# Graph layer on one core: destination ids loaded a block ahead, h stored in pieces, the test of order later on ScalarE

## Chip, cores and metric

The kernel runs on one core of one Trainium2 chip. The metric is the device time of one execution in microseconds (us). The engines are TensorE (PE; PEld is its weight load), VectorE (DVE), ScalarE (ACT), GpSimd (POOL) and SyncE (SP), which here only issues DMAs. Each engine runs its own program in order and waits on semaphores.

## What is computed

A graph layer with 6250 nodes, 206250 edges sorted by destination, and 96 values per node and edge:

```python
h = jnp.maximum(_layernorm(x, axis=-1), 0.0)
m = h[src] + edge_attr
aggr = jax.ops.segment_sum(m, dst, num_segments=N_NODES)
hidden = jax.nn.relu(aggr @ W1 + b1)
mlp_out = hidden @ W2 + b2
out = (1.0 + eps[0]) * h + mlp_out
x = x + out
```

## The kernel before, in words

The nodes lie in 49 tiles of 128. Blocks 0 to 44 (`NM` = 45) are worked one after another in the main loop; the last four tiles (`GATHERED` = 4) are fetched row by row beside it and are attached to blocks 14, 24, 34 and 42 (`ATTACHED`, line 37).

**One block of the main loop.** The sum of h over the sources of a block's edges is made by matrix products: from the packed source and destination keys VectorE compares four chunks of one-hot matrices (`chunk`, line 773: `z` and `lo_hot`), PE multiplies them in eight octets of eight products into `oct_ps` (`octet`, line 1074), ScalarE copies each octet out as counts `adj` (`read_octet`, line 920), and during the next block PE multiplies `adj` with h, which lies in SBUF in two fp16 halves (`hl`; `sum_slots`, line 1087). The edge values are added by a second product: `edges` with one-hot columns `hot` (`sum_edges`, line 1080), which VectorE makes from the destination ids (`edge_hots`, line 762) and ScalarE widens (`next_hots`). In block b, the sums of edges stand behind octet 2; VectorE makes the columns of block b + 1 behind its chunk 1. `hidden` and `project` are the two small layers, `finish` (line 780) adds the residual and makes the output tile.

**Keys and windows.** The keys of two blocks lie in one window of `packed_keys` in DRAM. POOL fetches windows by an indirect DMA (`fetch`, line 493), VectorE picks the one for two blocks ahead in every even block between chunk 0 and chunk 1 (`pick`, line 676; in block b it is window b/2 + 1, so in block 6 window 4), and PE turns it behind octet 2 (`next_keys`). There are three buffers; POOL fetches windows 0 to 3 in the start-up (lines 502 to 515). The next ones stand in the loop of gathers: POOL waits for `h_stored`, then for `gather_in` of the gathered block, and in front of the gather numbered i it fetches a window where `i * FETCH_PER >= (fetched - WINS - 1) * FETCH_EVERY` (lines 516 to 524). Window 4 comes in front of the gather i = 0.

**SP's queue.** `load(b)` (line 373) reads for each of four groups the start of the edges from a table into a register (`value_load`) and issues two DMAs, the destination ids (line 377) and the edges (line 378, 432 KB). Three buffers (`TURN`): blocks 0 to 2 at once, block b when the edges of block b - 3 are summed (`edges_done`). Behind block 3's load SP stores h to DRAM in two DMAs (lines 410, 412), behind block 5's it loads the first gathered block (`load_gathered`, lines 385 to 387, three DMAs for each of four groups), behind block 12's the second, and from block 7 on one output tile for each block (line 392).

**Gathers.** POOL adds rows of h from DRAM to the gathered edges with 36 indirect DMAs for each gathered block (line 528), held back to three in 4.33 blocks from `ROWS_FROM` on.

**Shared memory at the start.** `h_sb` lies over both gathered buffers, as do the destination ids `D` (in buffer 0) and source ids `S` (in buffer 1) from which the keys are packed. POOL writes the differences of neighbouring destinations (`steps`, line 500) into the memory of `lo_hot`; ScalarE sums the falls among them (line 950) ahead of the 49 rows of h (line 957), PE adds them up behind block 0 (line 1211), and VectorE keeps the result in block 2 (`keep_sorted`, line 741; where the edges are not in order, a slow path behind the main loop works the output again). The residual `x + (1 + eps) h` is made by VectorE from `h_sb` at the ends of blocks 2 to 8, first rows 36 to 48, then six rows at a time (`residual`, line 733), since the gathered loads write over h.

Of the kernel before, what the change touches and what calls it, by code (L numbers as in the profile page):

```python
# [35 lines left out]
GATHERED = 4  # L36
ATTACHED = (14, 24, 34, 42)
TAIL_CUTS = (8, 18, 34)
FETCH_EVERY = 23
FETCH_PER = 3  # L40
ROWS_FROM = 4
ROWS_EVERY = 13
# [3 lines left out]
DEVIATION_AT = (15, 24)  # L46
RES_FIRST = 36
RES_ROWS = 6


def build(nc, x, src, dst, edge, w1, b1, w2, b2, eps, out):
# [9 lines left out]
    MPAIRS = -(-NM // 2)  # L61
    GE = P * GT
    ELAST = E - GE
    GCOLS = PAIRS * 2 * GROUPS
# [22 lines left out]
    with ExitStack() as ctx:  # L87
# [18 lines left out]
        dst_sb = [sb(f"dst{k}", [P, GROUPS, GT], I32) for k in range(TURN)]  # L106
        gather_home = sb("gathered_edges", [P, 2, GROUPS, GT, C])
        gathered = [gather_home[:, k, :, :, :] for k in range(2)]
        gather_dst = [sb(f"gather_dst{k}", [P, GROUPS, GT], I32) for k in range(2)]
# [14 lines left out]

        h_sb = gather_home[:, :, :, :, :].rearrange("p k g t c -> p (k g t c)")[:, 0:NT * C].rearrange("p (t c) -> p t c", c=C)
        packed_lo = adj_home[:, :, :, :].rearrange("p k h n -> p (k h n)")[:, 0:4 * DW].rearrange("p (e four) -> p e four", four=4)[:, :, 2:4]
# [3 lines left out]
        S = scratch[1][:, 0:DW]  # L130
        steps = lo_home[0:DP + 1, :, :, :].rearrange("p k t n -> p (k t n)").bitcast(I32)[:, 0:DW]
        S_lo = scratch[1][:, DW:2 * DW]
# [193 lines left out]
        THIRDS = [slice(0, 16), slice(16, 32), slice(32, NT)]  # L326
        RES = [(RES_FIRST, NT)] + [(t, t + RES_ROWS) for t in range(0, RES_FIRST, RES_ROWS)]

# [12 lines left out]
        def gathered_buffer(j):  # L341
            return (j + 1) % 2

        def edge_rows(b):
            return edges[b % TURN]
# [4 lines left out]
        def _(sp):  # L350
# [21 lines left out]

            def load(b):
                k = b % TURN
                for g in range(GROUPS):
                    e0 = sp.value_load(e_tab[0:1, b * GROUPS + g:b * GROUPS + g + 1], min_val=0, max_val=ELAST)  # L376
                    sp.dma_start(dst_sb[k][:, g, :], dst[bass.ds(e0, GE)].rearrange("(p t) -> p t", t=GT)).then_inc(ids_in[k], 16)  # L377
                    sp.dma_start(edge_rows(b)[:, g, :, :], edge[bass.ds(e0, GE), :].rearrange("(p t) c -> p t c", t=GT)).then_inc(edges_in[k], 16)  # L378

            def load_gathered(j):  # L380
                k = gathered_buffer(j)
                for g in range(GROUPS):
                    at = (NM + j) * GROUPS + g
                    e0 = sp.value_load(e_tab[0:1, at:at + 1], min_val=0, max_val=ELAST)
                    sp.dma_start(gather_src[k][:, g, :], src[bass.ds(e0, GE)].rearrange("(p t) -> p t", t=GT)).then_inc(gather_in[k], 16)
                    sp.dma_start(gathered[k][:, g, :, :], edge[bass.ds(e0, GE), :].rearrange("(p t) c -> p t c", t=GT)).then_inc(gather_in[k], 16)  # L386
                    sp.dma_start(gather_dst[k][:, g, :], dst[bass.ds(e0, GE)].rearrange("(p t) -> p t", t=GT)).then_inc(gather_ids_in[k], 16)

            def store(b):
# [9 lines left out]

            sp.wait_ge(tab_ready, 1)  # L400
            load(0)
            load(1)
            load(2)
            sp.wait_ge(tab_ready, SPLITS)
            for b in range(TURN, NM):
                sp.wait_ge(edges_done, b - TURN + 1)
                load(b)
                if b == TURN:
                    sp.wait_ge(h_ready, 1)
                    sp.dma_start(h_dram[0:HALF * P, :].rearrange("(t p) c -> p t c", p=P), h_sb[:, 0:HALF, :]).then_inc(h_stored, 16)  # L410
                    sp.wait_ge(h_ready, 2)
                    sp.dma_start(h_dram[HALF * P:NT * P, :].rearrange("(t p) c -> p t c", p=P), h_sb[:, HALF:NT, :]).then_inc(h_stored, 16)
                if b == TURN + 2:
                    sp.wait_ge(h_stored, 32)
                    sp.wait_ge(res_ready, 1)
                    load_gathered(0)
                if b == TURN + 2 + len(RES):
                    sp.wait_ge(res_ready, len(RES))
                    load_gathered(1)
                if attached(b - TURN - 1) is not None and attached(b - TURN - 1) + 2 < GATHERED:  # L420
                    j = attached(b - TURN - 1)
                    sp.wait_ge(gather_summed, j + 1)
                    load_gathered(j + 2)
                if b >= STORE_LAG:
                    store(b - STORE_LAG)
                if attached(b - STORE_LAG) is not None:
                    store_gathered(attached(b - STORE_LAG))
# [45 lines left out]
        def _(pool):  # L473
# [41 lines left out]
            fetch(WINS)  # L515
            pool.wait_ge(h_stored, 32)
            for j in range(GATHERED):
                k = gathered_buffer(j)
                pool.wait_ge(gather_in[k], (j // 2 + 1) * (2 * 16 * GROUPS))
                for g in range(GROUPS):  # L520
                    for t in range(GT):
                        if ((j * GROUPS + g) * GT + t) * FETCH_PER >= (fetched - WINS - 1) * FETCH_EVERY and fetched < MPAIRS:
                            fetch(fetched)
                            fetched += 1
# [48 lines left out]
        def _(v):  # L573
# [206 lines left out]
            def finish(b):  # L780
                v.wait_ge(out_done, b + 1)
                if b < RES_FIRST:
                    v.wait_ge(res_ready, 2 + b // RES_ROWS)
                if b >= OBS:
# [19 lines left out]
            def finish_gathered(j):  # L804
                v.wait_ge(gather_out_done, j + 1)
                if j >= 1:
                    v.wait_ge(gather_stored, 16 * j)
                nc.vector.tensor_tensor(gather_ob[:, :], x_sb[:, NM + j, :], mlp_ps[:, GATHERED_OUT_AT:GATHERED_OUT_AT + C], ALU.add).then_inc(gather_out_ready, 1)

            for b in range(NM):  # L810
                if b == 1:
                    low_part(0)
                v.wait_ge(key_read, b // 2 + 1)
                if b == 0:
                    v.wait_ge(falls_ready, 1)
                chunk(b, 0)
                if b == 0:
                    normal(2)
                if b == 2:
                    keep_sorted()  # L820
                if b % 2 == 0 and b // 2 + 1 < MPAIRS:
# [20 lines left out]
                if 2 <= b < 2 + len(RES):  # L842
                    residual(b - 2)
            passes_needed()
            finish(NM - 4)
# [61 lines left out]
        def _(act):  # L907
# [39 lines left out]
            deviation(0)  # L947
            act.wait_ge(falls_clear, 1)
            act.wait_ge(steps_ready, 1)
            nc.scalar.activation(steps.bitcast(F32), steps, ACT.Relu, scale=-1.0, accum_out=falls[:, 0:1]).then_inc(falls_ready, 1)  # L950
            for t in range(NT):
# [34 lines left out]
            for b in range(NM):  # L986
# [25 lines left out]
                if b == 0:  # L1012
                    next_hots(1)
            for n in range(NM - 2, NM):
                next_turned(n)
                next_relu(n)
# [30 lines left out]
        def _(pe):  # L1047
# [103 lines left out]
            for b in range(NM):  # L1151
                here, behind = attached(b), attached(b - 1)
                for o in range(OCTS):
# [43 lines left out]
                    if b >= 1 and SLOTS_AFTER[o]:  # L1197
# [9 lines left out]
                        if SLOT_CUTS[o + 1] == NT:  # L1207
                            last.then_inc(agg_done, 1)
                if b == 0:
                    pe.wait_ge(falls_ready, 1)  # L1210
# [71 lines left out]
```

## Time and profile before

| what | value |
|---|---|
| time, median of 3 runs | 523.73 us (521.65 to 524.36) |
| the profiled execution's own time | 523.54 us |
| its span (first to last instruction) | 521.7 us |
| PE busy | 471.3 us (90%), 9174 products |
| DVE busy | 483.0 us (93%) |
| ACT busy | 414.5 us (79%) |
| POOL busy | 302.8 us (58%) |
| mean granted TensorE clock | 0.994 |

The profile is one execution; the time lies 1.8 us above its span. Busy shares are means over the whole span, with a start-up of about 40 us in which PE does little. In the timeline a row is start, duration, engine (SPq is the queue of DMAs that SP issues), line, operation, output<-input, count of merged instructions, and in brackets the idle time in front of it with what ended it.

### The profile page before, as it was taken

What the parts mean: (1) busy time and instruction counts of PE and PEld (TensorE: products, weight loads), DVE (VectorE), ACT (ScalarE), POOL (GpSimd) and SP (SyncE); (2) the same over time, 40 slices, a digit from 0 to 9 for tenths busy, and PEclk for the clock granted to TensorE, in tenths of its full rate; (3) what the DMA queues carried; (4) which work ended last, traced back from release to release, by engine and by line L of the source; (5) the groups of instructions that cost most, each with busy time, mean ns of one, the idle gap of its engine ahead of it and who ended that gap; (6) DMA issues with size and microseconds to landing.
All of it is one profiled execution on the core that took longest, in us unless ns stands there. A gap on an engine that the chain in (4) does not pass through costs nothing.

```text
span 521.7 us, 22553 instructions
## 1 busy us (share of the span) xinstructions
PE 471.3 (90%) x9174; PEld 449.4 (86%) x9174; DVE 483.0 (93%) x727; ACT 414.5 (79%) x637; POOL 302.8 (58%) x188
## 2 busy tenths in 40 slices
PE   0425999899999999999999999999999999999995
PEld 0315989899998999999999999999899999998994
DVE  7999999899998999889999999899999999999870
ACT  0798888588888778888888888888787888886871
POOL 1420000888888888888888888888888881000000
PEclk9999999899999999999999999999999999999998
DMA  8668988989799978999888889999888887765000
GB/s 232 223 214 256 282 239 241 274 232 240 187 252 239 292 182 215 248 236 282 235 207 224 186 210 238 273 265 225 208 209 202 206 213 187 193 204 147 6 10 20
DMA packets 96900, 110.01 MB, mean 211 GB/s; under 512 B 68934, under 2 KB 70586, under 8 KB 96664
## 3 DMA queue, kind: packets, MB, share of 16 engines
q1 hardware_dynamic: 74888, 98.39, 63.8%
q0 software_dynamic: 21904, 10.13, 15.4%
q8 instruction: 74, 1.21, 0.9%
q14 instruction: 34, 0.28, 0.2%
HBM read 102.00 MB, written 6.48 MB: 208 GB/s over the span
## 4 chain that ended last, share of the span: by engine, by line
PE 73%; SPq 7%; DVE 6%; ACT 6%; issue 5%; DMA 2%; DVEq 0%; ACTq 0%
PE agg_ps L1089 28%; PE oct_ps L1077 21%; PE agg_ps L1083 13%; PE key_ps L1101 5%; PE mlp_ps L1106 4%; ACT gathered_edges L957 2%; ACT adj L921 2%; DMA dst<-in_dst 1%; SPq L376 1%; DVE lo_hot L599 1%; SPq L378 1%; PE key_ps L1094 1%; SPq L386 1%; SPq L377 1%; DVE hot L606 1%
## 5 line engine op out<-in xcount | busy, mean ns | idle before, releaser
L921 ACT ACTIVATE adj<-oct_ps 128x784 f16<-128x784 f32 x360 | 299.6, 865 | 76.7 <-PE oct_ps L1077 71.2
L528 POOL DMA_INDIRECT gathered_edges<-h_rows,gather_src x144 | 263.5, 1830 | 44.2 <-issue 43.6
L1089 PE MATMUL agg_ps<-hl,adj 128*128 128x192 f16 x2205 | 233.3, 246 | 0.2 <-ACT adj L921 0.2
L599 DVE TENSOR_TENSOR lo_hot<-iota_z,key 128x2048 f16<-128x2048 f16 x180 | 219.3, 1218 | 0.0
L1077 PE MATMUL oct_ps<-z,lo_hot 128*128 128x98 f16 x2880 | 191.6, 209 | 13.7 <-DVE lo_hot L599 6.6
L1077 PEld LDWEIGHTS oct_ps<-z,lo_hot 128*128 128x128 f16 x2880 | 165.2, 99 | 16.8 <-issue 9.5
L1089 PEld LDWEIGHTS agg_ps<-hl,adj 128*128 128x128 f16 x2205 | 174.1, 98 | 2.4 <-ACT adj L921 0.5
L599 DVE TENSOR_TENSOR z<-z_marks,key 128x1568 f16<-128x1568 f16 x180 | 174.3, 968 | 0.2 <-PE oct_ps L1077 0.2
L1083 PE MATMUL agg_ps<-edges,hot 128*32 128x96 f32 x3240 | 78.0, 251 | 2.3 <-DVE hot L752 2.3
L1083 PEld LDWEIGHTS agg_ps<-edges,hot 128*32 128x32 f32 x3240 | 68.3, 112 | 7.7 <-DVE hot L752 2.6
L490 POOL DMA_INDIRECT win<-packed_keys,row_i x23 | 31.3, 1359 | 67.7 <-DMA gathered_edges<-in_edge_attr 60.3
L984 ACT ACTIVATE hot<-hot 128x1152 f32<-128x1152 f16 x44 | 51.4, 1169 | 1.7 <-PE agg_ps L1083 1.6
L599 DVE TENSOR_TENSOR hot<-iota_z,rel 128x1152 f16<-128x1152 f16 x44 | 33.3, 758 | 1.5
L1101 PE MATMUL key_ps<-aggT,w_sb 96*96 96x128 f32 x180 | 30.5, 292 | 2.2 <-issue 0.9
L934 ACT ACTIVATE hid<-key_ps,b_sb 96x128 f32<-96x128 f32 x90 | 27.2, 354 | 2.2 <-PE mlp_ps L1106 1.5
L1101 PEld LDWEIGHTS key_ps<-aggT,w_sb 96*96 96x96 f32 x180 | 21.3, 164 | 8.9 <-ACT key L909 2.9
L796 DVE TENSOR_REDUCE agg<-agg_ps 128x96 f32<-128x192 f32 x45 | 15.9, 354 | 13.3 <-PE agg_ps L1089 13.2
L1106 PE MATMUL mlp_ps<-w_sb,hid 97*128 97x96 f32 (+1 forms) x180 | 26.9, 272 | 0.7 <-ACT hid L934 0.7
L1106 PEld LDWEIGHTS mlp_ps<-w_sb,hid 97*128 97x128 f32 (+1 forms) x180 | 24.1, 194 | 0.9 <-ACT hid L934 0.9
L957 ACT ACTIVATE gathered_edges<-x_sb,shift,rstd 128x96 f32<-128x96 f32 x49 | 17.9, 453 | 0.6 <-DVE shift L623 0.6
L1094 PE MATMUL key_ps<-ident,agg 128*96 128x128 f32 x45 | 12.6, 280 | 5.4 <-issue 2.7
L786 DVE TENSOR_TENSOR ob<-x_sb,mlp_ps 128x96 f32<-128x96 f32 x45 | 11.2, 248 | 6.8 <-PE mlp_ps L1106 6.8
(145 smaller groups left out, 186.8 us busy)
## 6 DMA issues: line engine op xcount, KB each, us to landing
edges<-in_edge_attr SPq DMA_DIRECT2D x180, 432.0 KB
gathered_edges<-in_edge_attr SPq DMA_DIRECT2D x16, 432.0 KB
dst<-in_dst SPq DMA_DIRECT2D x180, 4.5 KB
gathered_edges<-h_rows,gather_src POOLq DMA_INDIRECT x144
out<-ob SPq DMA_DIRECT2D x45, 48.0 KB
packed_keys<-adj SPq DMA_DIRECT2D x1, 1632.0 KB, 5.9
h_rows<-gathered_edges SPq DMA_DIRECT2D x1, 1200.0 KB, 12.9
h_rows<-gathered_edges SPq DMA_DIRECT2D x1, 1152.0 KB, 8.4
```

The lines of the kernel that those rows point to most:

```text
L490: nc.gpsimd.indirect_dma_start(out=to[:, :, :].rearrange("p e two -> p (e two)"), out_offset=None, in_=keys_dram, in_offset=bass.IndirectO ...
L528: nc.gpsimd.indirect_dma_start(out=gathered[k][:, g, t, :], out_offset=None, in_=h_dram, in_offset=bass.IndirectOffsetOnAxis(ap=gather_src ...
L599: return nc.vector.tensor_tensor(out.rearrange("p t (w two) -> p t w two", two=2), marks[0:out.shape[0], 0:width].rearrange("p (o w two) - ...
L921: return nc.scalar.activation(adj[k][:, :, 2 * OCT * o:2 * OCT * (o + 1)].rearrange("p h (t q) -> p t h q", q=2), oct_ps[:, o % 2, :].rear ...
L934: last = nc.scalar.activation(to[0:C, j, :], key_ps[0:C, at + P * j:at + P * (j + 1)], ACT.Relu, bias=b1_sb[:, j:j + 1])
L957: last = nc.scalar.activation(h_sb[:, t, :], x_sb[:, t, :], ACT.Relu, bias=shift[:, t:t + 1], scale=rstd[:, t:t + 1])
L984: nc.scalar.activation(hot[b % 2][:, :, :], hot16[:, :, :], ACT.Copy).then_inc(hot_ready, 1)
L1077: last = nc.tensor.matmul(oct_ps[:, o % 2, P * t:P * t + ZW], lo_hot[o // 2][:, at, :], z[o // 2][:, at, :], start=True, stop=True)
L1083: last = nc.tensor.matmul(sums[GROUP * g:GROUP * (g + 1), :], hots[:, g * GT + t, :], rows[:, g, t, :], start=fresh and t == 0, stop=False ...
L1089: last = nc.tensor.matmul(agg_ps[buf][:, 0:2 * C], adj[buf][:, h, :], hl[:, h, :], start=False, stop=(h == NT - 1), skip_group_check=True)
L1101: last = nc.tensor.matmul(key_ps[0:C, at + P * j:at + P * (j + 1)], w1_sb[:, j, :], turned_sums[:, :], start=True, stop=True)
L1106: last = nc.tensor.matmul(mlp_ps[:, at:at + C], hidden_values[0:C + 1 - j, j, :], w2_sb[0:C + 1 - j, j, :], start=(j == 0), stop=(j == H - 1))
```

## The change

Destination ids and edges are loaded in two passes, the ids one block further ahead, each pass with its own register loads. The gathered home grows from 72 to 85 rows, so that `h_sb` lies over buffer 1 and new memory and leaves buffer 0 free; the gathered blocks change buffers. h is stored in five pieces of ten rows (the last of nine), one behind each of the edge loads of blocks 3 to 7. The first gathered load moves from block 5's turn in SP's loop to block 8's, the second from block 12's to block 16's. The first two gathered blocks are attached to blocks 16 and 26, gathers start two blocks later, and windows behind the fourth are fetched one step of the schedule earlier. The residual is made in 16 pieces (15 of three rows, one of four) at the ends of blocks 2 to 17. The test of order (`steps` now in buffer 0) moves on ScalarE from ahead of h to behind block 1's octets, PE's sum of it from block 0 to block 1, and `keep_sorted` to the end of block 2; VectorE's wait for the test ahead of its first chunk goes.

```diff
 GATHERED = 4
-ATTACHED = (14, 24, 34, 42)
+ATTACHED = (16, 26, 34, 42)
 TAIL_CUTS = (8, 18, 34)
...
 FETCH_PER = 3
-ROWS_FROM = 4
+ROWS_FROM = 6
 ROWS_EVERY = 13
...
 DEVIATION_AT = (15, 24)
-RES_FIRST = 36
-RES_ROWS = 6
+H_ROWS = 10
+RES_ROWS = 3
 
...
     GE = P * GT
+    H_PIECES = -(-NT // H_ROWS)
+    GATHER_ROWS = GROUPS * GT
+    assert NT >= GATHER_ROWS and GATHER_ROWS % RES_ROWS == 0
     ELAST = E - GE
...
         dst_sb = [sb(f"dst{k}", [P, GROUPS, GT], I32) for k in range(TURN)]
-        gather_home = sb("gathered_edges", [P, 2, GROUPS, GT, C])
-        gathered = [gather_home[:, k, :, :, :] for k in range(2)]
+        gather_home = sb("gathered_edges", [P, GATHER_ROWS + NT, C])
+        gathered = [gather_home[:, GATHER_ROWS * k:GATHER_ROWS * (k + 1), :].rearrange("p (g t) c -> p g t c", t=GT) for k in range(2)]
         gather_dst = [sb(f"gather_dst{k}", [P, GROUPS, GT], I32) for k in range(2)]
...
 
-        h_sb = gather_home[:, :, :, :, :].rearrange("p k g t c -> p (k g t c)")[:, 0:NT * C].rearrange("p (t c) -> p t c", c=C)
+        h_sb = gather_home[:, GATHER_ROWS:GATHER_ROWS + NT, :]
         packed_lo = adj_home[:, :, :, :].rearrange("p k h n -> p (k h n)")[:, 0:4 * DW].rearrange("p (e four) -> p e four", four=4)[:, :, 2:4]
...
         S = scratch[1][:, 0:DW]
-        steps = lo_home[0:DP + 1, :, :, :].rearrange("p k t n -> p (k t n)").bitcast(I32)[:, 0:DW]
+        steps = scratch[0][0:DP + 1, DW + 1:2 * DW + 1]
         S_lo = scratch[1][:, DW:2 * DW]
...
         THIRDS = [slice(0, 16), slice(16, 32), slice(32, NT)]
-        RES = [(RES_FIRST, NT)] + [(t, t + RES_ROWS) for t in range(0, RES_FIRST, RES_ROWS)]
+        RES_SHARED = GATHER_ROWS // RES_ROWS
+        RES = [(t, t + RES_ROWS) for t in range(0, GATHER_ROWS, RES_ROWS)] + [(NM, NT)] + [(t, min(t + RES_ROWS, NM)) for t in range(GATHER_ROWS, NM, RES_ROWS)]
+        assert 2 + RES_SHARED < ATTACHED[0] + 3
 
...
         def gathered_buffer(j):
-            return (j + 1) % 2
+            return j % 2
 
...
 
-            def load(b):
+            def load_ids(b):
                 k = b % TURN
...
                     sp.dma_start(dst_sb[k][:, g, :], dst[bass.ds(e0, GE)].rearrange("(p t) -> p t", t=GT)).then_inc(ids_in[k], 16)
+
+            def load_edges(b):
+                k = b % TURN
+                for g in range(GROUPS):
+                    e0 = sp.value_load(e_tab[0:1, b * GROUPS + g:b * GROUPS + g + 1], min_val=0, max_val=ELAST)
                     sp.dma_start(edge_rows(b)[:, g, :, :], edge[bass.ds(e0, GE), :].rearrange("(p t) c -> p t c", t=GT)).then_inc(edges_in[k], 16)
...
 
+            def store_h(piece):
+                t0, t1 = H_ROWS * piece, min(H_ROWS * (piece + 1), NT)
+                sp.wait_ge(h_ready, 1 if t1 <= HALF else 2)
+                sp.dma_start(h_dram[t0 * P:t1 * P, :].rearrange("(t p) c -> p t c", p=P), h_sb[:, t0:t1, :]).then_inc(h_stored, 16)
+
             def store(b):
...
             sp.wait_ge(tab_ready, 1)
-            load(0)
-            load(1)
-            load(2)
+            for b in range(TURN):
+                load_ids(b)
+                load_edges(b)
             sp.wait_ge(tab_ready, SPLITS)
+            sp.wait_ge(gather_hot, 1)
+            load_ids(TURN)
             for b in range(TURN, NM):
+                if b + 1 < NM:
+                    sp.wait_ge(narrow_ready, b - TURN + 1)
+                    load_ids(b + 1)
                 sp.wait_ge(edges_done, b - TURN + 1)
-                load(b)
-                if b == TURN:
-                    sp.wait_ge(h_ready, 1)
-                    sp.dma_start(h_dram[0:HALF * P, :].rearrange("(t p) c -> p t c", p=P), h_sb[:, 0:HALF, :]).then_inc(h_stored, 16)
-                    sp.wait_ge(h_ready, 2)
-                    sp.dma_start(h_dram[HALF * P:NT * P, :].rearrange("(t p) c -> p t c", p=P), h_sb[:, HALF:NT, :]).then_inc(h_stored, 16)
-                if b == TURN + 2:
-                    sp.wait_ge(h_stored, 32)
-                    sp.wait_ge(res_ready, 1)
+                load_edges(b)
+                if TURN <= b < TURN + H_PIECES:
+                    store_h(b - TURN)
+                if b == TURN + 5:
+                    sp.wait_ge(words_ready, 1)
+                    sp.wait_ge(falls_ready, 1)
                     load_gathered(0)
-                if b == TURN + 2 + len(RES):
-                    sp.wait_ge(res_ready, len(RES))
+                if b == TURN + 1 + RES_SHARED:
+                    sp.wait_ge(h_stored, 16 * H_PIECES)
+                    sp.wait_ge(res_ready, RES_SHARED)
                     load_gathered(1)
...
             fetch(WINS)
-            pool.wait_ge(h_stored, 32)
+            pool.wait_ge(h_stored, 16 * H_PIECES)
             for j in range(GATHERED):
...
                     for t in range(GT):
-                        if ((j * GROUPS + g) * GT + t) * FETCH_PER >= (fetched - WINS - 1) * FETCH_EVERY and fetched < MPAIRS:
+                        if ((j * GROUPS + g) * GT + t) * FETCH_PER >= (fetched - WINS - 2) * FETCH_EVERY and fetched < MPAIRS:
                             fetch(fetched)
...
                 v.wait_ge(out_done, b + 1)
-                if b < RES_FIRST:
-                    v.wait_ge(res_ready, 2 + b // RES_ROWS)
+                v.wait_ge(res_ready, b // RES_ROWS + (1 if b < GATHER_ROWS else 2))
                 if b >= OBS:
...
                 v.wait_ge(gather_out_done, j + 1)
+                v.wait_ge(res_ready, RES_SHARED + 1)
                 if j >= 1:
...
                 v.wait_ge(key_read, b // 2 + 1)
-                if b == 0:
-                    v.wait_ge(falls_ready, 1)
                 chunk(b, 0)
...
                     normal(2)
-                if b == 2:
-                    keep_sorted()
                 if b % 2 == 0 and b // 2 + 1 < MPAIRS:
...
                     residual(b - 2)
+                if b == 2:
+                    keep_sorted()
             passes_needed()
...
             deviation(0)
-            act.wait_ge(falls_clear, 1)
-            act.wait_ge(steps_ready, 1)
-            nc.scalar.activation(steps.bitcast(F32), steps, ACT.Relu, scale=-1.0, accum_out=falls[:, 0:1]).then_inc(falls_ready, 1)
             for t in range(NT):
...
                     next_hots(1)
+                if b == 1:
+                    act.wait_ge(falls_clear, 1)
+                    act.wait_ge(steps_ready, 1)
+                    nc.scalar.activation(steps.bitcast(F32), steps, ACT.Relu, scale=-1.0, accum_out=falls[:, 0:1]).then_inc(falls_ready, 1)
             for n in range(NM - 2, NM):
...
                             last.then_inc(agg_done, 1)
-                if b == 0:
+                if b == 1:
                     pe.wait_ge(falls_ready, 1)
```

## Rows read from the trace of the kernel before

**Rows 1.** Stretches of the span: us, busy time by engine, granted clock, DMA share, GB/s
```profile
200.00:300.00 100.00, 99.54 (x2012) 95.90 (x2010) 95.93 (x126) 84.33 (x128) 85.67 (x48) 1.00 0.91 229
```

**Rows 2.** Timeline of PE, edge sums of blocks 7 and 8: start, us, line, operation
```profile
119.15 1.69 PE L1083 MATMUL agg_ps<-edges,hot 128*32 128x96 f32 x72
...
129.03 1.69 PE L1083 MATMUL agg_ps<-edges,hot 128*32 128x96 f32 x72
```

**Rows 3.** Waits of VectorE from 100 to 500 us: total, times, longest
```profile
DVE rel L766 <- DMA dst<-in_dst: 6.1, 4, 2.2
```

**Rows 4.** Chain that ended last: edge sums three blocks apart
```profile
303.21 1.67 PE agg_ps L1083 x72
...
334.59 1.62 PE agg_ps L1083 x72
```

**Rows 5.** Timeline of POOL: windows 3 and 4, idle time before in brackets
```profile
29.55 1.02 POOL L490 DMA_INDIRECT win<-packed_keys,row_i  x1 [0.17 <-issue]
...
90.89 4.32 POOL L490 DMA_INDIRECT win<-packed_keys,row_i  x1 [60.33 <-DMA gathered_edges<-in_edge_attr]
```

**Rows 6.** Timeline of VectorE in block 6: the pick, chunk 1's second comparison
```profile
104.26 0.27 DVE L680 TENSOR_SCALAR keyT<-win,base 128x128 f16<-128x128 int32 x1
...
105.34 1.21 DVE L599 TENSOR_TENSOR lo_hot<-iota_z,key 128x2048 f16<-128x2048 f16 x1
```

**Rows 7.** Timeline of PE: edge sums of block 5, octet 2 of block 6
```profile
97.81 2.18 PE L1083 MATMUL agg_ps<-edges,hot 128*32 128x96 f32 x72
...
108.59 0.52 PE L1077 MATMUL oct_ps<-z,lo_hot 128*128 128x98 f16 x8
```

**Rows 8.** Timeline of SP's queue: loads, a store of h, the first gathered load
```profile
28.64 0.37 SPq L377 DMA_DIRECT2D dst<-in_dst  x1
...
49.29 0.33 SPq L377 DMA_DIRECT2D dst<-in_dst  x1
...
49.82 0.33 SPq L378 DMA_DIRECT2D edges<-in_edge_attr  x1
...
50.89 0.33 SPq L377 DMA_DIRECT2D dst<-in_dst  x1
...
54.98 0.43 SPq L410 DMA_DIRECT2D h_rows<-gathered_edges  x1
...
79.07 0.33 SPq L385 DMA_DIRECT2D gather_src<-in_src  x1
...
79.59 0.33 SPq L386 DMA_DIRECT2D gathered_edges<-in_edge_attr  x1
...
80.03 0.37 SPq L387 DMA_DIRECT2D gather_dst<-in_dst  x1
...
81.13 0.44 SPq L385 DMA_DIRECT2D gather_src<-in_src  x1
...
85.89 0.33 SPq L386 DMA_DIRECT2D gathered_edges<-in_edge_attr  x1
```

**Rows 9.** DMA issues: count, median us from issue to landing
```profile
group_ids<-in_dst,group_row_i POOLq DMA_INDIRECT x2, 2.5
```

**Rows 10.** Timeline of ScalarE: the test, h rows, octets 6 and 7 of block 1
```profile
20.15 1.55 ACT L950 ACTIVATE lo_hot<-lo_hot 127x1632 f32<-127x1632 int32 x1
...
28.20 2.97 ACT L957 ACTIVATE gathered_edges<-x_sb,shift,rstd 128x96 f32<-128x96 f32 x8 [0.58 <-DVE shift L623]
...
60.92 1.62 ACT L921 ACTIVATE adj<-oct_ps 128x784 f16<-128x784 f32 x2 [0.15 <-PE oct_ps L1077]
```

**Rows 11.** The line of the residual: shortest, median, longest ns, and its shapes
```profile
L738 DVE SCALAR_TENSOR_TENSOR x_sb<-gathered_edges,eps_sb,x_sb x7: 805/812/1512, 68.4 to 132.4; 128x576 f32<-128x576 f32 x6, 128x1248 f32<-128x1248 f32 x1
```

**Rows 12.** Stretches around block 5's sums, columns as in the first group
```profile
95.00:97.60 2.60, 0.60 (x13) 0.48 (x10) 1.53 (x5) 1.55 (x2) 1.99 (x3) 1.00 0.90 276
...
97.60:102.00 4.40, 4.40 (x85) 3.99 (x86) 4.40 (x5) 1.33 (x2) 3.79 (x3) 0.64 0.96 276
```

**Rows 13.** Timeline of SP's queue: one edge load in the middle of the run
```profile
274.98 1.78 SPq L378 DMA_DIRECT2D edges<-in_edge_attr  x1
```

## Prediction, made before the changed kernel was built or run

> **What bounds the kernel now.** I read the stretches first, then single engines around block 6, then SP's queue from its first load on. In the long middle the matrix engine is never idle: PE is busy 99.54 of 100 us at full clock [rows 1], and two edge sums in a row start 9.88 us apart [rows 2]. A block costs 9.88 us of PE, and only what keeps PE waiting lengthens the run. One such thing is in sight: VectorE sat idle for destination ids that had not landed, 6.1 us in four places after 100 us [rows 3], and PE felt part of it (three blocks took 31.38 us from 303.21 to 334.59 where 29.64 was due, so 1.74 lost [rows 4]).
>
> The start is what the change reorders, so three chains there matter. POOL issued window 3 at 29.55, then sat 60.33 us until the edges of the first gathered block had landed, and only then issued window 4, at 90.89 [rows 5]: in its program that fetch stands behind the wait on that load. VectorE's pick of window 4 stood ready for it at 104.26, in block 6, between chunks 0 and 1; chunk 1 was made by 106.56 [rows 6], and PE took octet 2 of block 6, the first that needs it, at 108.59 [rows 7]. The window was thus issued 13.4 us before its use. SP's queue feeds all this: a block's load is four pairs of DMAs, each pair behind a register load from the table, one pair per 1.60 us (50.89 less 49.29). Its two halves: the second DMA comes 0.53 after the first, the next pair's first, with the register load ahead of it, 1.07 after that. So a DMA takes 0.53 us, a register load 0.54, and a DMA with one of its own 1.07 [rows 8].
>
> **The change part by part.**
>
> *The gathered load moves from block 5's turn in SP's loop to block 8's.* It is issued behind the edges of block 8, and those wait for the edge sums of block 5 to be done. Window 4 stays behind this load on POOL, and it is still picked in block 6. So VectorE stops in block 6 until SP has come that far, with chunk 1 of block 6 and all of its later work behind it, and PE stops at octet 2.
>
> *Ids and edges of a block are loaded in two passes, each with its own register loads.* A block's 8 DMAs take 8 x 1.07 = 8.56 us of SP instead of 6.4, and with one output store (0.48) 9.04 of the 9.88. Up to the gathered load SP issues blocks 0 to 2 in both kinds (24), ids of block 3 (4), then six turns of 8 (ids 4 to 9, edges 3 to 8): 76 DMAs at 1.07. The first starts at 28.64 as before, the last 75 x 1.07 = 80.3 later, 108.9. Five h stores and one output store at 0.48 (0.43 for the one at 54.98 and some hundredths between) make it 111.8. The sums of block 5 ended at 97.81 + 2.18 = 99.99 [rows 7], so SP does not wait for them: it is late by its own issuing.
>
> *When window 4 comes.* The gathered load's first DMA starts 1.07 later, 112.9, its rows of three stand 2.06 apart, and the edges of the last row come at 112.9 + 3 x 2.06 + 0.52 = 119.6. Pushing back by full queues comes on top: the first 12 pairs took 20.65 us for 19.2, 7% more, and all 24 pairs with both h stores 50.4 us for 39.4, 11 us more [rows 8]. Over these 91 us that is 0 to 11; the new order sends the same bytes more slowly, so I take half of the 7%, 3.2. Landing: the last edges were issued at 85.89 and POOL went on at 90.59 (90.89 less its 0.30 of issue), 4.7 us. Window 4's own issue took 4.32 there, 1.02 for window 3 [rows 5], and another indirect fetch of the start lands 2.5 us after its issue begins [rows 9], so with an issue like window 3's about 1.4 behind the end of it; between 2.4 and 5.7 I take 4.0, the middle. So 119.6 + 3.2 + 4.7 + 0.3 + 4.0 = 131.8 for the pick, and 2.3 more for pick and chunk 1: PE gets octet 2 at 134.1 instead of 108.59. **That is +25.5 us**, bounds +20.7 (no pushing back, short issue) to +35.0.
>
> *What of the rest lies under this wait.* ScalarE's test of order took 1.55 us ahead of h [rows 10]. Its removal gains nothing: ScalarE sat 0.58 before the h rows at 28.20 for VectorE's shift, and would sit longer. In its new place it stands behind the reading of block 1's last two octets, which took 1.62 to 62.54, and PE waits for it before block 2: one reading (0.81) and the test with the fetch of its sum (about 1.8), 2.6 us of PE at most. Both places, the first edge sums, whose edges now come about 2 us later, and the h pieces lie before octet 2 of block 6, where PE waits over 20 us anyway, and none is on SP's chain. If that cover goes, the test costs up to 2.6. The two gathered buffers in exchanged order, the five h pieces in place of two stores (SP's part of them is in the sum above) and the moved keep test are nothing for the same reason.
>
> *After block 6.* Ids a block ahead take the four waits away: between 0 and 6.1, by the share that PE felt of the longest (1.74 of 2.2) at most 4.8 [rows 3, 4]; I take -4. The residual in 16 pieces for 7: 1.51 us for 13 rows and 0.81 for 6 [rows 11] give 0.10 a row and 0.21 a piece, so 9 pieces more are +1.9 of VectorE, which has lost its lead over PE; I take +1.5, bounds 0 and 1.9. PE's clock: after an idle of 2.00 us ahead of 97.6 the stretch from there to 102 was granted 0.64 on average, so part of it at 1.2 GHz [rows 12], and its sums took 2.18 for 1.69 [rows 2, 7]; with the matmuls behind, that one event cost about 1.7. After 25 us of idle it comes again, with VectorE pacing PE: 0 to 1.7, I take +0.5. The Trainium skill (TensorE: Matmul & The Clock Gate, Part 1) says that the throttled clock is the default and that activity releases it; by that rule every resumption after so long a stop starts slow, and the sum would be 1.2 us higher with the full 1.7. The one resumption in this trace agrees with it.
>
> Gathers start two blocks later, but for blocks 16 and 26 instead of 14 and 24: the first has ten blocks of room where it had nine, so 0. Sum: 25.5 - 4 + 1.5 + 0.5 = +23.5 us on the profiled execution's own 523.54, which is 0.2 under the median shown: **547.0 us**.
>
> **Rivals.**
>
> *SP is not late.* If register loads cost little where they come without a second DMA, SP would reach block 8's edges as block 5's sums end, at 99.99. Then edges of block 8 to 104.3, gathered edges issued by 111.5, landed 116.2, window 120.5, octet 2 at 122.8: +14.2, with the rest 12.2, 536. For it: nothing in the rows; against it: 1.07 is equal in both halves of a load and 1.10 before gathered rows. This is the least that the order of the code allows.
>
> *SP becomes the bound for the rest too.* With 9.04 of 9.88 it has 0.84 to spare a block. Edges of a block are due 3 x 9.88 - 1.69 = 28 us after the sums three blocks before, and land 4.3 + 0.3 + 4.7 = 9.3 after them: slack 18.7. Three later gathered loads cost 4 x 2.06 = 8.2 each, 24.7, mostly regained at 0.84 a block. But one pushed-back DMA as at 274.98 (1.78 for 0.33 [rows 13]) in every block makes the turn 10.5: 0.6 x 33 blocks + 24.7 - 18.7 = up to 26 us more; in every second block, some 3. Middle 15: 562. For it: DMA pushes back in many blocks before; against it: spreading ids between edges gives queues time.
>
> *The window is in time after all, faster.* Its place is POOL's wait ahead of window 4: it decides if the gathered edges' last DMA is issued by 106.3 - 4.0 - 0.3 - 4.7 = 97.3 (VectorE was 2.0 ahead of PE). SP's wait on block 5's sums ends only at 99.99, so this needs that wait passed earlier than the code allows, or window 4 issued ahead of the load, and I see neither. Then only the id waits and residual count: -6.1 + 1.9, 519.3.
>
> **How the numbers follow.** Forecast 547, chance 0.68; SP not late 0.12 (536); SP bound throughout 0.16 (562); window in time 0.02 (519); 0.02 for partial mixtures near no change. The range takes in the first three, from 536 to 566: the bounds of the big term (-4.8, +9.5) give 542 to 556, the rivals the ends. A measurement of this kernel tells about 0.5% (2.6 us) from no change; beyond it slower has 0.96, faster 0.02, same 0.02.
>
> **What would show it.** In the profile after: window 4 issued by POOL near 128, behind the gathered edges; VectorE idle by over 20 us before the key pick in block 6; PE idle as long before octet 2, with the granted clock at half behind it; SP's DMAs 1.07 apart without a wait from 28.6 to 120; no VectorE wait on destination ids afterwards; blocks of 9.9 later. It is wrong if window 4 lands before VectorE asks for it, if SP waits for block 5's sums (536), or if edge sums wait on edges later on (562).

## The result and the profile after

The changed kernel takes 558.37 us (median of 10 runs) and the kernel before 524.18 (10 runs beside them): ratio 1.062, 95% interval 1.058 to 1.067. The profiled execution took 556.98 us with a span of 555.1, 33.4 us more than the span before. The forecast was 547.0 with a range of 536 to 566. Ratios here and below leave out executions that were clearly slower than the others of the same kernel; medians take in all.

The page first: busy time by engine, then PE's busy tenths and the granted clock in 40 slices.

```profile
PE 471.8 (85%) x9174; PEld 450.0 (81%) x9174; DVE 484.5 (87%) x736; ACT 414.3 (75%) x637; POOL 310.5 (56%) x188
...
PE   1416899600999999999999999999999999999994
...
PEclk9999899855799999999999999999999999999998
```

PE does the work of before in the same busy time. The 33 us are one hole, in slices 8 and 9 (counted from 0), with the granted clock at half (1.2 of 2.4 GHz) in it and just behind it. Nothing else of that size differs.

POOL's timeline, with window 4 and the first gather:

```profile
29.06 1.02 POOL L508 DMA_INDIRECT win<-packed_keys,row_i  x1 [0.17 <-issue]
134.37 0.95 POOL L508 DMA_INDIRECT win<-packed_keys,row_i  x1 [104.29 <-DMA gathered_edges<-in_edge_attr]
144.69 1.66 POOL L546 DMA_INDIRECT gathered_edges<-h_rows,gather_src  x1 [9.37 <-PE agg_ps L1100]
```

Window 4 is issued at 134.37 instead of 90.89 [rows 5], behind the same landing. VectorE's timeline at the pick:

```profile
100.31 1.22 DVE L617 TENSOR_TENSOR lo_hot<-iota_z,key 128x2048 f16<-128x2048 f16 x1
137.17 0.29 DVE L698 TENSOR_SCALAR keyT<-win,base 128x128 f16<-128x128 int32 x1 [35.64 <-DMA win<-packed_keys,row_i]
138.26 1.22 DVE L617 TENSOR_TENSOR lo_hot<-iota_z,key 128x2048 f16<-128x2048 f16 x1
```

It finished chunk 0 of block 6 at 101.5, 2.8 us earlier than before (the pick followed at 104.26 there [rows 6]), and sat 35.64 us for the window. PE's timeline: the last work of block 5, octet 2 of block 6, the edge sums of blocks 6 and 7.

```profile
105.63 0.33 PE L1106 MATMUL agg_ps<-hl,adj 128*128 128x192 f16 x2
139.53 0.83 PE L1094 MATMUL oct_ps<-z,lo_hot 128*128 128x98 f16 x8 [33.58 <-DVE lo_hot L617]
...
141.28 3.11 PE L1100 MATMUL agg_ps<-edges,hot 128*32 128x96 f32 x72
...
152.99 1.69 PE L1100 MATMUL agg_ps<-edges,hot 128*32 128x96 f32 x72
```

Octet 2 starts 30.9 us later than before [rows 7]. The granted clock around it, by stretches (columns as in [rows 1]):

```profile
105.90:139.50 33.60, 0.06 (x1) 0.00 (x0) 2.33 (x4) 0.75 (x1) 0.95 (x1) 0.53 0.63 181
139.50:145.80 6.30, 5.95 (x91) 5.18 (x92) 6.27 (x10) 2.66 (x4) 1.11 (x1) 0.52 0.06 6
145.80:160.00 14.20, 14.20 (x269) 13.91 (x269) 13.75 (x19) 12.02 (x19) 12.37 (x7) 1.00 0.75 203
```

From octet 2 to octet 3 PE needs 6.27 us (139.53 to 145.80), almost all of it busy, and the edge sums take 3.11 us instead of 1.69 [rows 2]: half clock. So block 7's sums stand 33.8 us behind those of before [rows 2]. Then the blocks go at the old pace. The chain shows block 28's sums, which stood at 334.59 before [rows 4], 32.4 behind:

```profile
366.95 1.67 PE agg_ps L1100 x72
```

SP's queue is what window 4 waited for (merged rows: four DMAs of a pass in one):

```profile
28.17 3.59 SPq L382 DMA_DIRECT2D dst<-in_dst  x4
...
69.11 4.71 SPq L382 DMA_DIRECT2D dst<-in_dst  x4
74.58 3.65 SPq L388 DMA_DIRECT2D edges<-in_edge_attr  x4
78.28 0.44 SPq L402 DMA_DIRECT2D h_rows<-gathered_edges  x1
...
110.60 1.97 SPq L407 DMA_DIRECT2D out<-ob  x1
...
122.95 0.34 SPq L395 DMA_DIRECT2D gather_src<-in_src  x1
...
129.68 0.33 SPq L396 DMA_DIRECT2D gathered_edges<-in_edge_attr  x1
```

SP issues from 28 us to 130 without one wait and reaches the gathered load 25 us after block 5's sums ended (96.62 + 1.69 = 98.3). The first gathered load's last edges go out at 129.68, against 85.89 before [rows 8].

### The profile page after: what moved, and what is told of

Same layout as the page of the kernel before. It is cut to its first block, busy times and chain, and to the rows that moved or that the text cites. A ratio compares the mean times of both kernels' runs of the same rounds, so it can differ in the third digit from the quotient of the medians.

```text
span 555.1 us, 23106 instructions
## 1 busy us (share of the span) xinstructions
PE 471.8 (85%) x9174; PEld 450.0 (81%) x9174; DVE 484.5 (87%) x736; ACT 414.3 (75%) x637; POOL 310.5 (56%) x188
## 4 chain that ended last, share of the span: by engine, by line
PE 61%; SPq 21%; issue 7%; DVE 4%; DMA 3%; ACT 3%; DVEq 0%; ACTq 0%; POOLq 0%
PE agg_ps L1106 24%; PE oct_ps L1094 17%; PE agg_ps L1100 12%; SPq L381 5%; SPq L382 5%; PE key_ps L1118 4%; SPq L387 4%; SPq L388 4%; PE mlp_ps L1123 3%; ACT adj L937 2%; DMA edges<-in_edge_attr 1%; DVE hot L624 1%; PE key_ps L1111 1%; DVE lo_hot L617 1%; DMA gathered_edges<-in_edge_attr 1%
## 5 line engine op out<-in xcount | busy, mean ns | idle before, releaser
L546 POOL DMA_INDIRECT gathered_edges<-h_rows,gather_src x144 | 271.3, 1884 | 53.0 <-issue 43.0
L1094 PEld LDWEIGHTS oct_ps<-z,lo_hot 128*128 128x128 f16 x2880 | 165.2, 99 | 48.4 <-DVE lo_hot L617 33.8
L1100 PE MATMUL agg_ps<-edges,hot 128*32 128x96 f32 x3240 | 79.3, 253 | 5.0 <-DMA edges<-in_edge_attr 4.9
L1100 PEld LDWEIGHTS agg_ps<-edges,hot 128*32 128x32 f32 x3240 | 69.5, 113 | 10.9 <-issue 6.9
L698 DVE TENSOR_SCALAR keyT<-win,base 128x128 f16<-128x128 int32 x23 | 7.0, 303 | 35.7 <-DMA win<-packed_keys,row_i 35.6
L617 DVE TENSOR_TENSOR hot<-iota_z,rel 128x1152 f16<-128x1152 f16 x44 | 33.4, 758 | 1.5
```

The source lines that it names most:

```text
L546: nc.gpsimd.indirect_dma_start(out=gathered[k][:, g, t, :], out_offset=None, in_=h_dram, in_offset=bass.IndirectOffsetOnAxis(ap=gather_src ...
L617: return nc.vector.tensor_tensor(out.rearrange("p t (w two) -> p t w two", two=2), marks[0:out.shape[0], 0:width].rearrange("p (o w two) - ...
L1094: last = nc.tensor.matmul(oct_ps[:, o % 2, P * t:P * t + ZW], lo_hot[o // 2][:, at, :], z[o // 2][:, at, :], start=True, stop=True)
L1100: last = nc.tensor.matmul(sums[GROUP * g:GROUP * (g + 1), :], hots[:, g * GT + t, :], rows[:, g, t, :], start=fresh and t == 0, stop=False ...
```

## The experiments

All times are medians beside runs of the kernel before on the same chip (523.8 to 524.9). The theory: window 4, which VectorE needs in block 6, is held by POOL behind the gathered load that moved three turns later, and SP reaches that turn late by its own issuing. Rivals: SP's turn or its order is a bound by itself, or another part of the change makes the wait.

**E1, the changed kernel with window 4 fetched ahead of POOL's waits.**

```diff
-            fetched = WINS + 1
+            fetched = WINS + 2
             fetch(WINS)
+            fetch(WINS + 1)
```

> The changed kernel with one line more: POOL fetches window 4 right behind window 3, ahead of its waits on the h stores and the first gathered load. Theory (windows wait behind that load): the wait before the pick in block 6 is gone, and the same wait comes back in block 8 for window 5, now issued when the gathered edges have landed (near 134); octet 2 of block 8 near 139.5 instead of 128.4, so about 535, range 531 to 542. Rival (the load turn of SP itself is the bound, the window only shows it): edge sums wait instead and the time stays over 550.

546.3 us, ratio 1.040 (1.032 to 1.047): 12 faster than the changed kernel, but above the range given. POOL's timeline, windows 4 and 5, and VectorE's wait:

```profile
37.38 1.33 POOL L508 DMA_INDIRECT win<-packed_keys,row_i  x1 [7.24 <-PE key_ps L1090]
133.68 0.94 POOL L508 DMA_INDIRECT win<-packed_keys,row_i  x1 [94.97 <-DMA gathered_edges<-in_edge_attr]
```

```profile
DVE keyT L699 <- DMA win<-packed_keys,row_i: 18.6, 2, 14.6
```

Block 6's wait is gone (its sums are 2.4 us earlier than in the kernel before), and the wait comes back in block 8, whose sums are 11.5 later, as the theory said. What it had not counted follows: window 6 is late too (the second of the two waits), and the gathers, begun at 134.93, end 3.7 us late for block 16.

**E2, windows 4 and 5 ahead** (the same with one more `fetch`).

> As the run before, with window 5 fetched ahead of the waits as well. Theory: no wait for a window is left; the gathers still start near 134 and SP is still late, so edges of block 9 come about 6 us late and the gathers for block 16 just in time: 529, range 524 to 535. Rival (SP's turn is the bound): over 545, with PE waiting on edges before sums in blocks 6 to 10.

545.2 us, ratio 1.039 (1.035 to 1.043), above the range and at the rival's time. No wait in blocks 6 and 8 is left. The waits table names what takes their place:

```profile
DVE keyT L700 <- DMA win<-packed_keys,row_i: 10.6, 1, 10.6
```

```profile
PE agg_ps L1102 <- DMA edges<-in_edge_attr: 11.0, 3, 5.4
...
PE agg_ps L1102 <- DMA gathered_edges<-h_rows,gather_src: 4.2, 1, 4.2
```

Window 6, fetched eight gathers after the late start, holds VectorE in block 10; block 9 waits 5.4 us for edges, block 16 for gathers. So behind the one wait stood others of the same cause, and also the rival's: edges come late from SP, though in block 9 and not all through blocks 6 to 10.

**E3, one pass with one register load for a pair** (the loads of before; all else changed).

```diff
...
-                if b + 1 < NM:
-                    sp.wait_ge(narrow_ready, b - TURN + 1)
-                    load_ids(b + 1)
                 sp.wait_ge(edges_done, b - TURN + 1)
-                load_edges(b)
+                load(b)
```

> The changed kernel with ids and edges of a block loaded in one pass with one register load for a pair, as before; all else as changed. Theory (SP is late by its own issuing, and that is half of the wait): SP waits for the sums of block 5, the gathered edges are issued by 112 instead of 130, window 4 is picked near 121, octet 2 of block 6 comes near 123.5: 541, range 536 to 547, and VectorE waits on ids again. Rival (the double register loads are hidden by the wait on block 5's sums anyway): 553 to 560 as the changed kernel.

541.6 us, ratio 1.035 (1.031 to 1.039): as forecast. **E11** leaves the two passes and keeps in `starts` the register that the ids pass has loaded:

```diff
...
-                    e0 = sp.value_load(e_tab[0:1, b * GROUPS + g:b * GROUPS + g + 1], min_val=0, max_val=ELAST)
-                    sp.dma_start(edge_rows(b)[:, g, :, :], edge[bass.ds(e0, GE), :].rearrange("(p t) c -> p t c", t=GT)).then_inc(edges_in[k], 16)
+                    sp.dma_start(edge_rows(b)[:, g, :, :], edge[bass.ds(starts.pop((b, g)), GE), :].rearrange("(p t) c -> p t c", t=GT)).then_inc(edges_in[k], 16)
```

> The changed kernel, two passes and all, with only the register of a group kept from ids to edges, so 4 register loads a turn instead of 8. Theory (the register loads make SP late): the gathered load comes right behind the sums of block 5, window 4 near 118 to 121 instead of 134, as with one pass: 540, range 535 to 546. Rival (the order of two passes makes SP late, not the register loads): 553 to 560.

538.4 us, ratio 1.025 (1.019 to 1.031). **E4** is the kernel before with only the gathered load moved, and with it the attached blocks, the start of the gathers and the window steps:

```diff
-ATTACHED = (14, 24, 34, 42)
+ATTACHED = (16, 26, 34, 42)
...
-ROWS_FROM = 4
+ROWS_FROM = 6
...
-                if b == TURN + 2:
+                if b == TURN + 5:
...
-                        if ((j * GROUPS + g) * GT + t) * FETCH_PER >= (fetched - WINS - 1) * FETCH_EVERY and fetched < MPAIRS:
+                        if ((j * GROUPS + g) * GT + t) * FETCH_PER >= (fetched - WINS - 2) * FETCH_EVERY and fetched < MPAIRS:
```

> The kernel before with only the first gathered load moved from block 5's turn to block 8's, and with it the attached blocks (16, 26), the start of the gathers and the window steps as in the change; ids, h stores and the test of order as before. Theory: this one move makes the wait in block 6 by itself; SP waits for the sums of block 5 (100), octet 2 of block 6 near 125: 541, range 536 to 548. Rival (the wait comes from h in pieces or from the ids ahead): 521 to 527.

538.7 us, ratio 1.030 (1.026 to 1.034). All three times lie within the ranges expected. In all three, window 4 comes at nearly the same time. POOL's timelines of E3, E11 and E4:

```profile
117.51 0.95 POOL L497 DMA_INDIRECT win<-packed_keys,row_i  x1 [87.61 <-DMA gathered_edges<-in_edge_attr]
```

```profile
116.98 0.95 POOL L509 DMA_INDIRECT win<-packed_keys,row_i  x1 [86.83 <-DMA gathered_edges<-in_edge_attr]
```

```profile
118.28 0.95 POOL L490 DMA_INDIRECT win<-packed_keys,row_i  x1 [88.05 <-DMA gathered_edges<-in_edge_attr]
```

So the move alone costs 15 us, in the kernel before as well, and the four extra register loads of a turn the other 17 to 20; that the passes are two costs nothing (E11 has both and is no slower than E3).

**E10, the changed kernel with the test of order back ahead of h.**

```diff
             deviation(0)
+            act.wait_ge(falls_clear, 1)
+            act.wait_ge(steps_ready, 1)
+            nc.scalar.activation(steps.bitcast(F32), steps, ACT.Relu, scale=-1.0, accum_out=falls[:, 0:1]).then_inc(falls_ready, 1)
             for t in range(NT):
...
-                if b == 1:
-                    act.wait_ge(falls_clear, 1)
-                    act.wait_ge(steps_ready, 1)
-                    nc.scalar.activation(steps.bitcast(F32), steps, ACT.Relu, scale=-1.0, accum_out=falls[:, 0:1]).then_inc(falls_ready, 1)
...
-                if b == 1:
+                if b == 0:
                     pe.wait_ge(falls_ready, 1)
```

> The changed kernel with only the test of order back ahead of h. Theory: both places lie ahead of the wait for window 4, whose end SP's queue sets, so nothing changes: 558, range 554 to 562, the pick of window 4 again near 137 and VectorE's wait some 3 us longer. Rival (the early blocks set SP's time, and the test's 3 us show): 553 to 555.

558.8 us, ratio 1.065 (1.058 to 1.071), the changed kernel's own. VectorE's pick of window 4 again:

```profile
136.51 0.29 DVE L698 TENSOR_SCALAR keyT<-win,base 128x128 f16<-128x128 int32 x1 [36.49 <-DMA win<-packed_keys,row_i]
```

VectorE's wait is 0.85 longer, where some 3 was expected, and the time stays. So what the test costs ahead of the wait does not move its end.

**E5 to E9 take the wait away** and ask what the other parts are worth: windows 4 and 5 ahead as in E2, and the first gathered load at block 5's turn again (into the buffer that h leaves free).

```diff
-                if b == TURN + 5:
+                if b == TURN + 2:
```

E5 is just that.

> The changed kernel with windows 4 and 5 fetched ahead of POOL's waits and the first gathered load back at block 5's turn (into the buffer that h leaves free). Theory: no wait for windows or gathers is left, but SP is still late by its double register loads: the load put in 8.3 us earlier pushes edges of block 6 to about 112, some 5 us late, and later gathered loads cost 1 to 3 more: 530, range 525 to 536. Rival (with the gathered load early nothing of the wait is left and the ids ahead pay): 516 to 522.

545.5 us, ratio 1.041 (1.034 to 1.047): far above. PE's waits in E5:

```profile
PE agg_ps L1102 <- DMA edges<-in_edge_attr: 13.7, 4, 5.2
```

With the gathered load early, SP's late turns reach PE as late edges. The h pieces cost something here too: POOL started the gathers only when the last piece of h was stored, at 124.53 where the kernel before started at 95.52, and PE waited 3.5 us for them at block 16.

```profile
124.53 2.09 POOL L548 DMA_INDIRECT gathered_edges<-h_rows,gather_src  x1 [55.23 <-DMA h_rows<-gathered_edges]
```

E6 adds E11's kept registers.

> As the run before, and the register with the start of a group is kept from the ids of a block to its edges one turn later, so a turn has 4 register loads instead of 8, and SP's turn takes 6.4 us again. Theory: SP is not late, no edges or windows are waited for, VectorE no longer waits for ids (6.1 us after 100 and 1.7 before): 520, range 515 to 525. Rival (ids ahead gain nothing, what they save comes back in other waits): 523 to 527.

525.6 us (12 runs), ratio 1.000 (0.996 to 1.004): the kernel before's time, above the theory's range and within the rival's. Against E5 the register loads are 20 us once more, but the ids ahead win nothing, though VectorE has no wait for ids left. E7 is E6 with the test in front, edited as in E10.

> As the run with kept registers, and the test of order back on ScalarE ahead of h and PE's sum of it behind block 0, so that only this part of the change is undone. Theory (its removal ahead of h gained nothing, its new place costs PE 2.6 us before block 2 that VectorE's pace mostly hides): equal to that run within 0.5, or up to 1 faster. Rival (ScalarE starts h earlier without it and the whole start gains 1.7): 1.5 to 2 slower than that run.

521.7 us (12 runs), ratio 0.992 (0.988 to 0.996): 3 to 4 faster than E6 (with a ratio interval that just clears E6's) and 0.8% faster than the kernel before, the one version clear of both. The expectation missed. PE's timelines, E6 and then E7, the first line of E6 being the sum of the test, the others the edge sums of block 2:

```profile
64.45 0.38 PE L1231 MATMUL mlp_ps<-falls,ones 127*128 127x1 f32 x2 [1.77 <-ACT gathered_edges L1033]
...
67.08 1.69 PE L1103 MATMUL agg_ps<-edges,hot 128*32 128x96 f32 x72
```

```profile
63.88 1.69 PE L1102 MATMUL agg_ps<-edges,hot 128*32 128x96 f32 x72
```

E6 is 3.2 us later there, 1.4 of it already at block 1's sums (56.02 against 54.65), and its blocks up to 8 stay 2 to 5 later. In these two profiled executions E7 loses its lead between blocks 9 and 11, by late edges and by idle time of PE that has no releaser in the profile, and ends no earlier (523.0 us against 522.1). So the traces do not show where the medians' difference comes from.

E8 is E5 with one pass as in E3, E9 is E8 with the test in front.

> Windows 4 and 5 ahead and the first gathered load at block 5's turn, with ids and edges in one pass as before, h in pieces, residual in 16 pieces and the late test as changed. Theory: id waits are back, 3 to 5 slower than with ids ahead and kept registers, so as the kernel before: 524, range 520 to 528. Rival (ids ahead are worth nothing): equal to the run with kept registers.

524.5 us (12 runs), ratio 0.999 (0.995 to 1.003). The theory's time, and its reason not: E6, with ids ahead, is no faster.

> As the run with one pass and the early gathered load (windows 4 and 5 ahead, h in pieces, 16 pieces of residual), with the test of order back ahead of h. Theory, formed after the run with kept registers lost 4 us to the one with the test in front: the late test costs PE some 3 us before block 2 that no later stage gives back, so this is 2 to 4 faster than the one-pass run: 521.5, range 518 to 524. Rival (the 4 us between those two were chance between runs): 523.5 to 525.5, as the one-pass run.

522.7 us (6 runs), ratio 0.995 (0.989 to 1.001): 1.8 under E8, within the expectation, but the intervals overlap. Over both pairs the medians put the late test at 2 to 4; in the traces E9 leads E8 by 1.9 at block 2's sums and by 0.4 at block 5's. The price over a whole run stays open.

## Why the prediction was right, and where its terms were off

**The mechanism held.** Window 4 behind the late gathered load, VectorE stopped in block 6 between chunks 0 and 1, PE stopped at octet 2: the profile shows each, E1 moved the wait to block 8 by fetching one window ahead, E4 made it in the kernel before with that one move.

**SP late by its own issuing** held: E3 and E11 each took 17 to 20 us off by taking register loads away. Its size was off. The first DMA of the gathered load came 94.8 us after SP's first, for 84.3 by plain counting: 10.5 us more, near the upper bound of 11; I had taken 3.2, on the ground that the same bytes sent more slowly push back less. As I read it, they came no slower where it counts: an edge pass sends four loads in 3.6 us, and the ids pass behind it (4.71 for the plain 3.54 at 69.11) and the stores (1.97 at 110.60) paid. Not all of it is the queue pushing a DMA back: the register loads grew too. The chain through that ids pass, with L381 the read of the table for the register and L382 the DMA's issue:

```profile
69.61 0.81 SPq L381
...
72.07 0.70 SPq L382
...
72.81 0.27 SPq L381
...
73.49 0.33 SPq L382
```

Why the reads of the table grew is not shown.

**The window's landing** was 2.8 us (134.37 to 137.17) for 4.0: its issue took 0.95, the short end. The +25.5 for octet 2 became +30.9.

**The clock** was the second missed size: +0.5 taken, 1.7 as the bound. From octet 2 to octet 3 PE took 2.9 us more than the 3.35 of the kernel before (108.59 to 111.94), with only 0.3 idle. VectorE did not pace PE there, as I had assumed: it had chunk 1, all that octets 2 and 3 need, by 139.48 and chunk 2 by 142.86, while PE at half clock came to octet 3 only at 145.80. The granted clock was 0.53 in the hole, 0.52 behind it and 1.00 from 145.80 on. The Trainium skill (TensorE: Matmul & The Clock Gate, Part 1) says that the throttled clock is the default until activity releases it, and these rows agree.

**Ids ahead**, -4 taken: from block 7 to the end the lag shrank by 1.3 only (33.8 to 32.5 at the last block's sums). The step that failed is the share of VectorE's waits that PE felt. The 1.74 us that three blocks had lost were put down to the longest id wait, but the kernel before has the two small layers of the attached block 24 in that stretch, 1.26 us of PE's work, and behind VectorE only 0.39 of idle. PE's rows from 303.21 to 334.59, and its wait for VectorE's sum from 100 to 500 us, both before:

```profile
304.77 0.68 PE L1101 MATMUL key_ps<-gather_aggT,w_sb 96*96 96x128 f32 x4
...
316.00 0.58 PE L1106 MATMUL mlp_ps<-w_sb,gather_hid 97*128 97x96 f32 x4
...
334.28 0.31 PE L1094 MATMUL key_ps<-ident,agg 128*96 128x128 f32 x1 [0.39 <-DVE agg L796]
```

```profile
PE key_ps L1094 <- DVE agg L796: 2.0, 3, 0.8
```

So the 6.1 us of VectorE's waits reached PE as 2.0 at most, where the forecast took 4. E6 against E8 shows no gain either, though E8 is a weak test, with 3.0 us of id waits in its profile.

**The residual's 16 pieces**, +1.5 taken, cost nothing that shows: between blocks 7 and 11 the lag does not grow.

**The test of order** was rightly put under the wait (E10). The step "if that cover goes, up to 2.6" fits the traces at full clock: from block 1's sums to block 2's PE took 11.06 us in E6 and 9.23 in E7, 11.07 in E8 and 8.95 in E9, so the late test costs 1.8 to 2.1 there, near PE's wait of 1.77. It does not hold where the clock falls: in the changed kernel PE's stop of 1.78 us for the test was followed by a granted clock of 0.51 from 63.50 to 67.00, and the same stretch took 12.65 for E10's 8.96, 3.7 more. In E6, after a stop of the same length, the clock stayed at 1.00. That VectorE's pace would hide it (E7's expectation) was wrong at block 2.

**The rivals.** SP not late (536) fell by SP's queue itself; it is what E3, E4 and E11 made. There the last gathered edges, which this rival had at 111.5, go out at 112.83, 113.30 and 111.89, and the times are 538 to 542. SP as the bound for the rest (562) did not come: after 150 us PE waited 0.9 us for edges in the changed kernel,

```profile
PE agg_ps L1100 <- DMA edges<-in_edge_attr: 0.9, 2, 0.6
```

because, as I read it, the hole let SP catch up: it issued nothing from 131.0 to 141.13. In E2 and E5, without that hole, PE waited 11.0 and 13.7 us for edges over the whole run, against 4.9 here. The faster rival never had a chance as long as the fetch stood behind the load.

The sum as measured: +30.9 (octet 2), +2.9 (half clock), -1.3 (the rest of the blocks), +0.9 (the tail, whose last wait of SP for output stores grew from 1.0 to 3.0) is the 33.4 of the span. The range was in part lucky. The bounds of the big term alone gave 542 to 556; the small terms, clock and ids above all, took the time past that, and it lies inside only because the upper end was set by a rival that did not come.

## What to carry to other kernels

When a load is moved in a queue, look for work on other engines that stands behind its wait in program order without needing its data: here a key window needed six blocks in, queued behind a transfer it has nothing to do with. Count the sequencer's own time too: splitting a loop in two doubled its register loads, and a queue with 92% of its time planned has little room for being pushed back (E2 and E5; the changed kernel itself kept up only behind its hole). And a long wait hides what lies ahead of it, so the worth of the other parts shows only when it is gone (E10 against E6 and E7).

## What was not expected of the hardware

That a register load in front of each DMA doubles SP's time was in the forecast; E6 shows it by taking the load away: four edge loads with one took 3.59 us, four with the register kept 1.88. Less expected, the saving shrinks on a busy queue: in E11 the passes of kept registers at 90.29 and 101.03 took 3.04 and 3.31. SP's timelines of the changed kernel and of E6, block 0:

```profile
32.52 3.59 SPq L388 DMA_DIRECT2D edges<-in_edge_attr  x4
```

```profile
31.89 1.88 SPq L389 DMA_DIRECT2D edges<-in_edge_attr  x4
```

The issue of a window by POOL, 4.32 us in the kernel before [rows 5], took 0.95 in the changed kernel, E3, E4 and E11, where SP had stopped loading by then. In the changed kernel the next window, at 146.66 with SP loading again, took 3.73. No run takes SP's loads away alone, so that they are the cause is not shown.
